# Graph network kernel, count stage: packed column words, wide one-hots, fewer steps for the segment tables

## What was changed

A loop round of the count stage takes 32 segments in four groups of eight, instead of 16 in four of four. VectorE writes the 16 one-hots of a group with one compare of 128x2048, whose second operand is the f32 node number spread over 128 columns, read straight from one joined table `seg_key`; the copies of the keys to small buffers are gone. Two PSUM columns are packed into one word of the table, and TensorE's sequencer takes a round's 16 words and unpacks them with 32 register operations. In the segment stage the 625 starts lie over 125 partitions by 5, after a way through DRAM, so a chunk is summed in 6 steps instead of 25. The scatter of ids is divided anew: 475, 60 and 247 columns instead of 360, 80 and 342.

```diff
+GC = 8
-SEG_LOOPS = SEG // STEP
+SEG_LOOPS = SEG // (Q * GC)
+HALF = Q * GC // 2
+PACK = 4096
...
+    F = 5
+    RF = slice(0, NBK // F)
...
+                sp.wait_ge(laid, 4)
+                sp.dma_start(flat_dram[0:1, :].rearrange("a (d s) -> (a d) s", d=NB), start[R]).then_inc(reloaded, 16)
+                sp.dma_start(flat_dram[1:2, :].rearrange("a (d s) -> (a d) s", d=NB), change[R]).then_inc(reloaded, 16)
+                sp.wait_ge(reloaded, 32)
+                sp.dma_start(spread_out[:], flat_dram.rearrange("t (p j) -> p t j", j=F)).then_inc(reloaded, 16)
...
-                    for s in range(NB):
-                        n = x * NB + s
+                    for j in range(F + 1):
+                        n = x * (F + 1) + j
                         pe.wait_ge(pasts, n + 1)
-                        pe.matmul(pc[:, x % 2, 0, 0:w], k.ones_h[R, :], past[:, n % 4, 0:w], start=(s == 0), stop=(s == NB - 1))
-                        mm = pe.matmul(pc[:, x % 2, 1, 0:w], change[R, s:s + 1].to_broadcast([NB, P]), past[:, n % 4, 0:w],
-                                       start=(s == 0), stop=(s == NB - 1))
-                        if s == 0:
-                            mm = pe.matmul(pc[:, x % 2, 2, 0:w], k.ones_h[R, :], past[:, n % 4, 0:w], start=True, stop=True)
+                        if j < F:
+                            pe.matmul(pc[:, x % 2, 0, 0:w], k.ones_h[RF, :], past[:, n % 4, 0:w], start=(j == 0), stop=(j == F - 1))
+                            mm = pe.matmul(pc[:, x % 2, 1, 0:w], change_h[:, j:j + 1].to_broadcast([NBK // F, P]), past[:, n % 4, 0:w],
+                                           start=(j == 0), stop=(j == F - 1))
+                        else:
+                            mm = pe.matmul(pc[:, x % 2, 2, 0:w], k.ones_h[R, :], past[R, n % 4, 0:w], start=True, stop=True)
...
+                dve.tensor_copy(change_h[:], spread_out[:, 1, :]).then_inc(shaped, 1)
...
+                        rows, first = (RF, spread_out[:, 0, j:j + 1]) if j < F else (R, start[R, 0:1])
+                        dve.tensor_scalar(past[rows, n % 4, 0:w], iota_seg[rows, at:at + w], first, None, ALU.is_ge
...
+                    pair = slot_f[:, 0:w].rearrange("a (n t) -> a n t", t=2)
+                    link(dve.tensor_scalar(slot_f[:, 0:w], slot_i[:, 1, 0:w], float(2 * P), None, ALU.mult))
+                    dve.scalar_tensor_tensor(k.seg_at[0:1, at // 2:(at + w) // 2], pair[:, :, 1], float(PACK), pair[:, :, 0], ALU.mult, ALU.add)
...
+                    dve.tensor_tensor(k.seg_key[:, at:at + w, 0], px[:, 0, 0:w], negsb[:, at:at + w], ALU.add).then_inc(out_v, 1)
...
-                            reuse(dve, accumulated, n, Q, each=G)
-                            dve.wait_ge(staged, n + 1)
-                            for g in range(G):
-                                dve.tensor_scalar(src_hot[:, s, g, :], k.iota_h[:], src_key[:, s, g:g + 1], None, ALU.is_equal)
-                                ins = dve.tensor_scalar(dst_hot[:, s, g, :], k.iota_h[:], dst_key[:, s, g:g + 1], None, ALU.is_equal)
-                            ins.then_inc(onehots, 1)
-                            if not isinstance(n, int) or n + Q < Q * SEG_LOOPS:
-                                keys_of(n + Q, s)
-                keys_of(0, 0), keys_of(1, 1), keys_of(2, 2), keys_of(3, 3)
+                            reuse(dve, accumulated, n, Q, each=GC)
+                            dve.tensor_tensor(hot[:, s].rearrange("p g t e -> p (g t) e"), over_blocks(k.iota_h[:], [P, 2 * GC, P]),
+                                              wide(k.seg_key[:, ds(n * GC, GC), :].rearrange("p g t -> p (g t)"), 2 * GC, [P, 2 * GC, P]),
+                                              ALU.is_equal).then_inc(onehots, 1)
                 body(0)
-                with dve.Fori(1, SEG_LOOPS - 1) as i:
+                with dve.Fori(1, SEG_LOOPS) as i:
...
+                words = [pe.alloc_register(f"pair{n}") for n in range(HALF)]
+                registers = [pe.alloc_register(f"at{n}") for n in range(Q * GC)]
+                until = [pe.alloc_register(f"until{s}") for s in range(Q)]
+                bounded = [pe.alloc_register(f"bounded{s}") for s in range(Q)]
...
-                    pe.load(registers, k.seg_at[0:1, ds(i * Q * G, Q * G)])
+                    pe.load(words, k.seg_at[0:1, ds(i * HALF, HALF)])
                     pe.load(until, k.seg_free[0:1, ds(i * Q, Q)])
                     for reg, least in zip(until, bounded):
                         pe.reg_alu(least, reg, 2, ALU.max)
+                    for n, pair in enumerate(words):
+                        pe.reg_alu(registers[2 * n], pair, PACK - 1, ALU.bitwise_and)
+                        pe.reg_alu(registers[2 * n + 1], pair, 12, ALU.logical_shift_right)
                     column = [pe.snap(reg, donate=True, min_val=0, max_val=15 * 2 * P) for reg in registers]
                     free = [pe.snap(reg, donate=True, min_val=2, max_val=NBK + 1) for reg in bounded]
                     for s in range(Q):
                         pe.wait_ge(onehots, i * Q + s + 1)
                         pe.wait_ge(freed, free[s])
-                        for g in range(G):
-                            at = column[s * G + g]
-                            pe.matmul(slots[:, ds(at, P)], dst_hot[:, s, g, :], src_hot[:, s, g, :], start=False, stop=True,
-                                      skip_group_check=True)
-                            pe.matmul(slots[:, ds(at + P, P)], src_hot[:, s, g, :], dst_hot[:, s, g, :], start=False, stop=True,
+                        for g in range(GC):
+                            at = column[s * GC + g]
+                            src_hot, dst_hot = hot[:, s, g, 0, :], hot[:, s, g, 1, :]
+                            pe.matmul(slots[:, ds(at, P)], dst_hot, src_hot, start=False, stop=True, skip_group_check=True)
+                            pe.matmul(slots[:, ds(at + P, P)], src_hot, dst_hot, start=False, stop=True,
                                       skip_group_check=True).then_inc(accumulated, 1)
...
-        attention_stage(k, by_dst, sum0, even0, IdScatter(k, by_src, "ia", 0, 360))
+        attention_stage(k, by_dst, sum0, even0, IdScatter(k, by_src, "ia", 0, 475))
...
-        segment_stage(k, by_dst, IdScatter(k, by_src, "ic", 360, 440))
-        counts_stage(k, count_dst, count_src, IdScatter(k, by_src, "id", 440, FULL + 1))
+        flat_dram = nc.dram_tensor("seg_flat", (2, NBK), F32).ap()
+        segment_stage(k, by_dst, IdScatter(k, by_src, "ic", 475, 535), flat_dram)
```

More of the change, by code:

```diff
@@ L651, in tmp_tiles, with segment_stage @@
     return mask[:].rearrange("p s i -> p (s i)")[:, 0:J]
-def segment_stage(k, o, ids):
+def segment_stage(k, o, ids, flat_dram):
     nc = k.nc
@@ L663, in segment_stage @@
     R = slice(0, NB)
+    F = 5
+    RF = slice(0, NBK // F)
+    reloaded, shaped = k.sem("sg_reloaded"), k.sem("sg_shaped")
     with ExitStack() as c:
@@ L667, in segment_stage @@
         grid = k.sb("sg_grid", [P, 10, NB], F32, c)
-        change = k.sb("sg_change", [P, NB], BF16, c)
-        past = k.sb("sg_past", [NB, 4, 512], BF16, c)
+        change = k.sb("sg_change", [P, NB], F32, c)
+        spread_out = k.sb("sg_spread_out", [NBK // F, 2, F], F32, c)
+        change_h = k.sb("sg_change_h", [NBK // F, F], BF16, c)
+        past = k.sb("sg_past", [NBK // F, 4, 512], BF16, c)
         tile = k.sb("sg_tile", [P, SEG], F32, c)
@@ L684, in _ @@
             def _(sp):
-                sp.wait_ge(laid, 3)
+                sp.wait_ge(laid, 4)
[3 more added lines that the diff above has]
+                sp.dma_start(spread_out[:], flat_dram.rearrange("t (p j) -> p t j", j=F)).then_inc(reloaded, 16)
                 sp.dma_start(k.seg_ends[0:1, :].rearrange("a (d s) -> a d s", d=NB), whole[R, 3, :]).then_inc(flat, 16)
@@ L740, in _ @@
                     act.wait_ge(expanded, x + 1)
-                    act.copy(k.seg_lo[:, at:at + w], px[:, 1, 0:w]).then_inc(out_a, 1)
+                    act.copy(k.seg_key[:, at:at + w, 1], px[:, 1, 0:w]).then_inc(out_a, 1)
             @block.vector
@@ L768, in _ @@
                 dve.wait_ge(based, 2)
-                link(dve.tensor_tensor(change[R, 0:1], val[R, 0:1], px[R, 0, 1:2], ALU.subtract))
+                dve.tensor_tensor(change[R, 0:1], val[R, 0:1], px[R, 0, 1:2], ALU.subtract).then_inc(laid, 1)
+                dve.wait_ge(laid, 4)
                 dve.tensor_scalar(key[:, 0, :], o.slot[:, :, 0], 0.0, -4096.0, ALU.is_lt, ALU.mult).then_inc(keyed, 1)
@@ L777, in _ @@
                 dve.wait_ge(keyed, 3)
+                dve.wait_ge(reloaded, 48)
+                dve.tensor_copy(change_h[:], spread_out[:, 1, :]).then_inc(shaped, 1)
+                dve.wait_ge(shaped, 1)
                 for x, (at, w) in enumerate(chunks):
-                    for s in range(NB):
-                        n = x * NB + s
+                    for j in range(F + 1):
+                        n = x * (F + 1) + j
                         if n >= 4:
```

(57 more changed lines are left out.)

## What the kernel has to compute

```python
edge_index = jnp.stack([src, dst])
...
# layer 1: agg[s] = sum of msg[d] over the edges s -> d
msg = (Xn @ msg_w + msg_b)[dst]
agg = jax.ops.segment_sum(msg, src, num_segments=n)
...
# layer 3, three times: agg[d] = sum of x[s] over the edges s -> d
msg = x[src]
agg = jax.ops.segment_sum(msg, dst, num_segments=n)
```

## The kernel as it stood

| what | before |
|---|---|
| median of 3 runs | 5983.52 us (5974.48 to 5996.06) |
| profiled execution | 5980.49 us, its span 5978.7 us |
| attention stage, last VectorE work | 1740.3 us from the start; GpSimd idle for 161.45 us before its next stage |
| building of the segment sums (`sg_past`) | 1752.1 to 1822.5 us |
| count stage | 1876.6 to 2570 us |
| its granted TensorE clock, 2000 to 2570 us | 0.50 |
| its busy shares, 2200 to 2400 us | TensorE 119.83, VectorE 174.46, ScalarE 123.57, GpSimd 84.91 of 200 us |
| SyncE's issues of the stores of successive bank pairs | 2201.32, 2202.80, 2204.29 us |
| ScalarE, copy out and clearing of a bank, x313 | 584 and 589 ns |

### Profiler output for the unedited kernel

One profiled execution on the slowest core, in us unless ns is written; L12 is line 12 of the kernel. 1 busy time (PEld: TensorE's weight loads), 2 busy tenths in 40 slices (PEclk: granted clock), 3 DMA queues, 4 the chain that ended last, 5 costly groups with the idle time before them and its releaser, 6 DMA issues. The chain is left out here.

```text
span 5978.7 us, 108483 instructions
## 1 busy us (share of the span) xinstructions
PE 4054.4 (68%) x27840; PEld 3339.3 (56%) x27841; DVE 3606.1 (60%) x11532; ACT 1572.5 (26%) x4579; POOL 3146.9 (53%) x3236
## 2 busy tenths in 40 slices
PE   4333333299987556538577777764899999949775
PEld 3222222299963444434466666664788888835333
DVE  7444444388886888866677777775544444450123
ACT  2000000299950356620111111111233333310000
POOL 1777777677426773000277777750677777710000
PEclk9955555599976555559788888876999999979888
DMA  7121111322200245517122222240223233336643
GB/s 226 53 54 54 52 54 52 67 54 52 52 26 15 78 120 146 159 41 264 54 77 76 77 77 77 77 61 11 73 77 77 76 77 77 76 43 246 241 177 141
DMA packets 597905, 536.15 MB, mean 90 GB/s; under 512 B 315474, under 2 KB 531278, under 8 KB 584990
## 3 DMA queue, kind: packets, MB, share of 16 engines
q1 hardware_dynamic: 481182, 370.32, 20.6%
q0 software_dynamic: 116608, 164.52, 10.8%
HBM read 389.07 MB, written 145.43 MB: 89 GB/s over the span
## 5 line engine op out<-in xcount | busy, mean ns | idle before, releaser
L1283 POOL DMA_INDIRECT es_rows<-table_kv,es_far x832 | 813.6, 978 | 876.2 <-ACT es_far L1277 648.0
L1283 POOL DMA_INDIRECT ms_rows<-table_a,ms_far x832 | 812.6, 977 | 457.4 <-ACT ms_far L1277 235.4
L275 POOL DMA_INDIRECT rows_by_dst<-rk_rows,at x782 | 757.5, 969 | 351.1 <-issue 237.8
L275 POOL DMA_INDIRECT ids_by_src<-src_meta,at x782 | 760.6, 973 | 279.2 <-issue 246.3
L440 PE MATMUL rk_po<-rk_rhs,rk_oht 128*128 128x200 f32 x400 | 203.1, 615 | 619.2 <-DVE rk_m L592 619.2
L881 PE MATMUL ct_slots<-ct_src_hot,ct_dst_hot 128*128 128x128 bf16 x1408 | 366.6, 285 | 283.3 <-issue 160.6
L440 PEld LDWEIGHTS rk_po<-rk_rhs,rk_oht 128*128 128x128 f32 x400 | 102.5, 317 | 642.0 <-DVE rk_m L592 524.0
L1040 PE MATMUL es_sums<-es_rows,es_woh 128*128 128x193 f32 x1664 | 425.3, 412 | 0.0
L1601 DVE TENSOR_SCALAR ms_oht<-ms_nodes,iota_col 128x512 bf16<-128x512 f32 x208 | 156.1, 751 | 380.1 <-PE ms_nodes L1047 378.3
L608 DVE TENSOR_TENSOR rk_weighed<-rk_rows,att_m 128x512 f32<-128x512 f32 x100 | 69.8, 698 | 520.1 <-DMA rk_rows<-in_edge_attr 520.1
L853 DVE TENSOR_SCALAR ct_src_hot<-iota_h,ct_src_key 128x128 bf16<-128x128 bf16 x1408 | 363.3, 263 | 32.2 <-PE ct_slots L883 22.1
(11 more groups left out here) (463 smaller groups left out, 10285.3 us busy)
## 6 DMA issues: line engine op xcount, KB each, us to landing
sg_gs_rows<-count_src SPq DMA_DIRECT2D x75, 1600.0 KB, 6.2
count_src<-ct_out SPq DMA_DIRECT2D x625, 64.0 KB
gs_rows<-count_dst SPq DMA_DIRECT2D x25, 1600.0 KB, 6.1
count_dst<-ct_out SPq DMA_DIRECT2D x312, 128.0 KB
rows_by_dst<-blank_row SPq DMA_DIRECT2D x1, 28288.0 KB
at_rows<-rows_by_dst SPq DMA_DIRECT2D x208, 136.0 KB
ms_feat<-rows_by_dst SPq DMA_DIRECT2D x208, 128.0 KB
rk_rows<-in_edge_attr SPq DMA_DIRECT2D x390, 64.0 KB
```

Source lines behind the costliest of these rows:

```text
L275: pool.indirect_dma_start(table, bass.IndirectOffsetOnAxis(ap=at[0:lanes, place:place + 1], axis=0), rows[0:lanes], None).then_inc(sent, 16)
L1283: pool.indirect_dma_start(rows[:, s, g, 0:table.shape[1]], None, table, bass.IndirectOffsetOnAxis(ap=far[:, s, g:g + 1], axis=0)).then_inc ...
```

## On the chip

The kernel now needs 1.5% less time.

| what | before | after |
|---|---|---|
| median | 5983.83 us (4 runs, 5974.48 to 5996.06) | 5895.35 us (4 runs, 5888.43 to 5901.33) |
| ratio | 1 | 0.9851 (0.9829 to 0.9872) |
| profiled span | 5978.7 us | 5891.1 us |
| start of the segment stage to start of the count stage | 1744.0 to 1876.6, 132.6 us | 1739.3 to 1834.6, 95.3 us |
| count stage to the next load | 1876.6 to 2573.7, 697.1 us | 1834.6 to 2483.3, 648.7 us |

The kernel is 88.5 us faster by the medians and 87.6 us by the two profiled executions. Of the 87.6 us, 37.3 come from the segment stage and 48.4 from the count stage; 4.7 us came ahead of them, and 2.8 us went after. Those two are no effect that can be told from chance: in the four experiments, which have the code ahead of the segment stage in common with the change, that stage starts anywhere from 1738.6 to 1746.9 us.

The account below looks back on a forecast made before the run. VectorE and TensorE were taken to bound the count stage together, TensorE alone after the change. 113 us less there and 41 us less in the segment stage: 5983.5 - 113 - 41 = about 5830 us, range 5770 to 5895 us.

Parts of the forecast that it names:

- The segment stage: Segment sums before the count stage: 57 of 75 steps of about 0.8 us go, 41 us less in all.
- the way through DRAM: Segment stage: bringing the starts into their new layout through DRAM adds about 5 us.
- The wide compare: Count stage, VectorE: at most 2.4 us for 2048 elements, 9.7 us for 32 segments instead of 15.
- The strongest way to a slower kernel: Count stage: compare with spread f32 operand takes 4.7 us a group, kernel about 6080 us; chance of slower 0.02.
- TensorE then sets the pace: Count stage: TensorE bounds a round of 32 segments at 12.8 us, times 44 is 563 us.
- The unpacking: Head of TensorE's count-stage round: 32 added register operations of about 0.04 us, entered as 1.3 us.
- The stores as a floor in the second half: Count stage, second half: SyncE issues 1.48 us apart bind as well, 214 pairs, 317 us; stage about 580 us.
- The clock: Count stage: the clock was expected to stay at 0.50.
- The new split of GpSimd's scatter: It fits: 115 more columns, 146 us, in an idle 161 us; 60 columns, 76 us, in the segment stage.

## Looking back

### Why the prediction was right in direction and too large in size

**Main cause.** The change gained 88.5 us where 154 us were forecast (5895.35 us against 5830, right at the upper end of the range of 5770 to 5895), because its unpacking took back what the wider groups gave. The count stage runs in rounds, and at the head of each TensorE stands while its sequencer, the part that issues its instructions, reads a table into registers. The change halved the number of heads, but the 32 register operations that unpack the table words take about 96 ns each, 3.1 us in every head. With plain words in place of the packed ones, and nothing else altered, the kernel took 5828.58 us instead of 5895.35. With 32 such operations more in each head it took 6024.52 us.

**The segment stage: the steps right, the total near by two misses that offset each other.** The forecast was 41 us less, from 57 fewer steps of 0.8 us (46 us) and 5 us for the way through DRAM. The stage got 37.3 us shorter. The steps' stretch fell by 45 us, from about 71 to 26 us. The way through DRAM set the first step back by 1.8 us against the stage's start and not by 5, but the end of the stage came some 6 us later after the steps than before, which was put at nothing: there it waits for GpSimd's scatter (see below).

**The wide compare: right.** At most 2.4 us for 128x2048 was read off an instruction of half the width; it took 2.29 us, and VectorE stopped being a bound. The strongest way to a slower kernel, a compare twice as long, did not come.

**TensorE then sets the pace: right.** The forecast round was 2.85 us of old head, 1.3 us of unpacking, 32 segments of 0.244 us and 0.8 us of gaps, 12.8 us. Measured were 14.56 us on the mean, with four groups at 2.21 us, close to what was forecast for them (the 0.244 us per segment and the 0.2 us gap give 2.15), so the whole difference is in the head: 5.90 us against 4.15.

**The unpacking: the step that failed.** It was sized by the duration of the register operations in the trace, 36 to 42 ns, which gave 1.3 us. That duration is not the distance from one to the next. The distance is about 96 ns: 32 operations more lengthened the head by 3.07 us. So the term is 3.1 us. 44 rounds times the missing 1.8 us are some 77 us. The count stage gained 48.4 us where 113 were forecast, 65 us less; that it was not the full 77 us has its reason mainly in the next step. The trace of the kernel before had no run of such operations in which the distance could have been read.

**The stores as a floor in the second half: not reached.** The forecast let SyncE's 1.48 us per bank pair bind there and added some 17 us for it (580 against 44 times 12.8 us). With the unpacking in it the round was too slow for that: 14.56 us for 32 segments is 1.62 us for a pair of about three and a half. That the stage missed its forecast by 65 us and not by 77 is owed to this term, which was worked out for a shorter round than the one that came; so much is luck. With plain words the stores did bind, late: a pair took 1.47 us between 2200 and 2400 us, and the rounds from 2296 us on cost about 18 us more than those before.

**The clock: wrong, and without effect.** TensorE's clock was expected to stay at 0.50 (1.2 GHz) in the count stage. The mean granted clock after the change was 0.64 there, with stretches at either level. Two groups of the same round after the change, one at each level, by the busy times in windows of 2.2 us (length; busy time of TensorE, its weight loads, VectorE, ScalarE and GpSimd, with the instructions in brackets; then the granted clock, the DMA share and GB/s):

```profile
2407.40:2409.60 2.20, 2.19 (x16) 1.67 (x16) 0.00 (x0) 2.03 (x5) 0.00 (x0) 0.50 0.64 191
2411.90:2414.10 2.20, 2.08 (x17) 1.52 (x17) 2.20 (x2) 2.03 (x4) 0.00 (x0) 1.00 0.67 202
```

The group at 1.2 GHz runs from 2407.41 to 2409.63 us, the one at 2.4 GHz from 2411.87 to 2414.08 us, start to next start: 2.22 and 2.21 us. The matmuls with register addresses come about 0.12 us apart at either level, so the clock buys nothing here. The Trainium skill ("Advanced Engine Details and Errata", section "Clock Domains") says that TensorE's sequencer runs at 1.2 GHz whether or not the array does more; the trace agrees in that a group takes 2.21 us at either level, but no run here measures the sequencer's clock.

**The new split of GpSimd's scatter: right in two stages, wrong in the third.** 475 columns fitted into the attention stage with 14.35 us of idle time left, and the last scatter of the count stage started at 2290.4 us, 185 us before TensorE's last matmul. For the segment stage the forecast was that 60 columns, 76 us, fit because the stage stays longer. It lasted 95.3 us, but its scatters ran from 1740.8 to 1825.9 us, and GpSimd waits at the end until they have landed: it stood 7.9 us after the last one, with VectorE's last work done at 1826.0 us. VectorE's gap to the next stage grew from 1.10 to 7.27 us, so by the trace the 60 columns hold the stage about 6 us longer than its other work does. At the 1.27 us a column of the forecast that is an estimated five columns too many; the old 80 would have held it longer still. No run moved columns alone.

### What to carry to other kernels

Cost register work on an engine's sequencer by the starts of successive operations, not by the duration that a record gives: here 36 ns were recorded and about 96 ns passed. Packing two values into a word pays only if unpacking is cheaper than loading, and here a loaded word cost 79 ns and the two operations for a packed one about 192 ns. When two engines are nearly level, as VectorE and TensorE were here (the wide compare, with groups of four and plain words, took the count stage from 697 to 652 us), relieving one is worth only the small difference, and the next gain has to come from the other's serial part: halving the number of register heads without the packing took it to 583 us. Work that is shifted into a stage beside the critical path needs room for its landing too, not only for its issue.

### What the runs showed of the hardware

- A register operation of TensorE's sequencer takes about 96 ns where its record says 36 ns; 32 more of them made the head of a round 3.07 us longer (5.90 to 8.97 us, means).
- Loading registers from SBUF costs 79 ns for each further word (1.36 us for 16, 2.63 us for 32, medians).
- Register operations whose results are overwritten unread do not reach the chip (with the 32 unpacking operations written twice, the trace has 32 in a round and the kernel took 5898.88 us against 5895.35), so doubling a suspected cost needs operations whose results are used.
- GpSimd stood 7.9 us between the end of its last scatter of the segment stage and its first of the next, in all five traces in which those scatters ran to the end of the stage.
- GpSimd's indirect DMAs take longer beside VectorE's wide compare. In the count stage one took 963 ns on the mean before, 1537 ns after, with the 128x2048 compare beside it, and 1160 ns with the 128x1024 one. With the same 128x2048 compare the mean follows how close together the compares come: 1618 ns at a round of 12.6 us, 1537 at 14.6 and 1401 at 17.6. In the count stage it was off the path in every run. The Trainium skill ("SBUF — State Buffer", section "Who interferes with whom") has VectorE and GpSimd share one pair of SBUF ports under an exclusive lock, which by another section of that page ("SBUF: two separate sides") a VectorE instruction with two SBUF inputs takes against a GpSimd instruction that reads SBUF; the trace agrees in that the mean rose by 574 ns when the compare got a second SBUF input, but the compare became sixteen times as wide too, and no run here separates the ports from other causes.

These are the groups of GpSimd in the count stage, after and before:

```profile
L278 POOL DMA_INDIRECT ids_by_src<-src_meta,at x247 | 379.7, 1537 | 85.7 <-issue 77.8 <-POOLq L80 7.9
```

```profile
L275 POOL DMA_INDIRECT ids_by_src<-src_meta,at x342 | 329.2, 963 | 127.9 <-issue 108.3 <-POOLq L77 19.6
```
